# Cross attention in a decoder layer: keys and queries laid out by a turn through DRAM instead of block products

**Profile.** The page is one execution under the profiler, slowest core; times in us unless marked ns, Lnnn a source line. Parts: engine busy times, 40 slices in busy tenths (PEclk is TensorE's granted clock), DMA queues, the critical chain, the costliest instruction groups (busy, mean ns, idle before and its releaser), DMA issues. The chain is left out here.

```text
span 1415.5 us, 28664 instructions
## 1 busy us (share of the span) xinstructions
PE 1260.8 (89%) x9931; PEld 998.8 (71%) x9931; DVE 1007.8 (71%) x3422; ACT 586.9 (41%) x1106; POOL 642.0 (45%) x510
## 2 busy tenths in 40 slices
PE   5999999999869999999999999999999945899993
PEld 2566666666547777787877878878778734799992
DVE  6879888987646878878788787887878742344441
ACT  2323333333223554545545455554555422244441
POOL 1335454545444435434564645646365541344442
PEclk9999999999988999999999999999999977999997
DMA  4999900000000120212212221122212248744444
GB/s 131 214 208 214 211 0 1 0 1 1 1 26 22 59 71 16 73 63 69 73 38 82 75 72 61 51 82 71 76 33 68 74 157 302 207 79 78 81 65 116
DMA packets 83107, 117.53 MB, mean 83 GB/s; under 512 B 9097, under 2 KB 70486, under 8 KB 82902
## 3 DMA queue, kind: packets, MB, share of 16 engines
q1 hardware_dynamic: 62454, 94.06, 23.6%
q0 software_dynamic: 12304, 14.10, 6.0%
q10 hardware_dynamic: 8208, 7.53, 1.9%
HBM read 81.53 MB, written 64.09 MB: 103 GB/s over the span
## 5 line engine op out<-in xcount | busy, mean ns | idle before, releaser
L1312 DVE CUSTOM_DVE_ANT_0 scored<-psum_c,bias_row 100x362 f32<-100x362 f32 x512 | 261.5, 530 | 76.1 <-issue 71.6
L1142 ACT ACTIVATE probs<-psum_c 121x800 f32<-121x800 f32 (+1 forms) x192 | 161.1, 839 | 83.4 <-PE psum_c L982 82.0
L956 PE MATMUL psum_c<-keys,qb_hi 128*100 128x362 f32 x512 | 175.0, 368 | 12.4 <-DVE row_max L1312 9.6
L1976 POOL DMA_INDIRECT acc_scratch<-y,x x57 | 88.0, 1543 | 142.3 <-DMA acc_scratch<-y,x 111.5
L1230 POOL TENSOR_TENSOR rstd_c<-var_eps_c,neg_half_c 100x1 f32<-100x1 f32 x32 | 17.9, 559 | 280.6 <-DVE var_eps_c L1272 280.6
L979 PE MATMUL psum_c<-shift,shift_w 116*121 116x400 f32 (+1 forms) x384 | 141.4, 368 | 0.7 <-DVE shift L1321 0.7
L286 PE MATMUL psum_m<-u_t,w_in 128*128 128x400 f32 x320 | 130.3, 540 | 6.9 <-DVE acc L525 6.7
L981 PE MATMUL psum_c<-qb_hi,keys 128*121 128x400 f32 (+1 forms) x384 | 134.0, 349 | 0.0
L982 PE MATMUL psum_c<-qb_lo,keys 128*121 128x400 f32 (+1 forms) x384 | 132.9, 346 | 0.0
L1223 POOL TENSOR_TENSOR qb_hi<-q_hi,block 128x800 fp32r<-128x800 f32 x64 | 97.6, 1548 | 65.1 <-DVE q_lo L1299 65.1
L956 PEld LDWEIGHTS psum_c<-keys,qb_hi 128*100 128x100 f32 x512 | 82.6, 166 | 55.7 <-DVE row_max L1312 42.3
(11 more groups left out here) (225 smaller groups left out, 3158.8 us busy)
## 6 DMA issues: line engine op xcount, KB each, us to landing
slot_scratch<-in_empty SPq DMA_DIRECT2D x3, 8643.0 KB, 89.2
w_f<-split_scratch SPq DMA_DIRECT2D x8, 2048.0 KB, 17.5
ctx_raw<-in_ctx_t SPq DMA_DIRECT2D x32, 361.0 KB, 4.6
ws_raw<-in_w SPq DMA_DIRECT2D x16, 512.0 KB, 5.9
split_scratch<-ws_hi SPq DMA_DIRECT2D x16, 512.0 KB, 2.8
split_scratch<-ws_lo SPq DMA_DIRECT2D x16, 512.0 KB, 4.4
x<-slot_scratch ACTq DMA_DIRECT2D x57, 129.0 KB, 2.5
x_res<-in_x SPq DMA_DIRECT2D x8, 400.0 KB
```

The lines of the kernel that those rows point to most:

```text
L956: pe.matmul(psum[0:L, KV + (h + 1) % 2, 0:CP], qb_hi[p][:, g, j * L:(j + 1) * L], keys[p][:, g, :], start=True, stop=True).then_inc(pe_max, 1)
L1142: act.activation(probs[pr][0:rows, c, :].rearrange("p (a b) -> p a b", a=2), psum[0:rows, SCORE + 2 * (i % 2):SCORE + 2 * (i % 2) + 2, 0:H ...
L1312: dve.tensor_tensor_reduce(out=scored[h % 2][:], in0=psum[0:L, KV + (h + 1) % 2, 0:CP], in1=bias_row[:], scale=1.0, scalar=-3e38, op0=ALU. ...
```

**Starting point.**

| | us |
|---|---|
| median of 3 runs (1416.58 to 1420.75) | 1420.74 |
| the profiled execution | 1417.31 |
| its span in the profile | 1415.5 |
| TensorE busy (matmuls) | 1260.8 (89%) |
| VectorE busy | 1007.8 (71%) |
| GpSimd busy | 642.0 (45%) |
| ScalarE busy | 586.9 (41%) |

**Task.**

```python
x = x + mamba2(layernorm(x), ...)
x = x + cross_attention(layernorm(x), ctx, ctx, mask, Wq, Wk, Wv, Wo)
x = x + mixture_of_experts(layernorm(x), Wg, W1, W2)     # 8 experts, top 2

def cross_attention(queries, keys, values, mask, Wq, Wk, Wv, Wo):   # 16 heads of DK = 16
    q = einsum('bsd,hdk->bhsk', queries, Wq)              # 32 x 16 x 100 x 16
    k = einsum('bsd,hdk->bhsk', keys, Wk)                 # 32 x 16 x 361 x 16
    v = einsum('bsd,hdk->bhsk', values, Wv)
    attn = einsum('bhsk,bhtk->bhst', q, k) / sqrt(DK)
    attn = where(mask == 0, -inf, attn)
    o = einsum('bhst,bhtk->bhsk', softmax(attn), v)       # heads side by side: 256
    return einsum('bse,de->bsd', o, Wo)
```

**Modification.** The products with the 0/1 pattern go. The high and low parts of keys and queries are stored to two scratch tensors in DRAM and loaded back in another layout: heads in pairs, and on 96 partitions the three terms that are summed, 32 rows for each (high key by high query, low key by high query, high key by low query). A pair's queries lie block-wise in 256 columns, of which 200 are used; the rest is zeroed once. A score tile then takes one matmul for each of its two pairs of heads, and `shift` last. The maxima use the same two tiles, one matmul for each head as before. To make room for the turn, keys and queries are projected two sequences ahead instead of one; values and maxima stay one ahead. The roundings of keys and queries take one instruction where there were two or four. The reductions no longer have a small memset in front that held their waits.

```diff
...
+PAIRS, PL = NH // 2, 2 * DK
+TERMS = 3
+QW = 256
...
-        q_hi = sb("q_hi", [P, KD, 2, L], F32R)
-        q_lo = sb("q_lo", [P, KD, 2, L])
-        qb_hi = pair("qb_hi", [P, NG, HG * L], F32R)
-        qb_lo = pair("qb_lo", [P, NG, HG * L], F32R)
-        keys = pair("keys", [P, NG, CP], F32R)
+        q_hi = sb("q_hi", [P, KD, L], F32R)
+        q_lo = sb("q_lo", [P, KD, L], F32R)
+        k_hi = sb("k_hi", [P, KD, CP], F32R)
+        k_lo = sb("k_lo", [P, KD, CP], F32R)
+        keys = pair("keys", [TERMS * PL, PAIRS, CP], F32R)
+        queries = pair("queries", [TERMS * PL, PAIRS, QW], F32R)
...
+        TURNS = TERMS + 2 * TERMS
+        KEY_TERM = (0, 1, 0)
+        QUERY_TERM = (0, 0, 1)
...
-        max_t = psum[0:NH, SCORE, HG * L:HG * L + L]
+        def q_psum():
+            return psum[:, MISC, 0:KD * L].rearrange("p (k l) -> p k l", k=KD)
+        max_t = psum[0:NH, O, NG * L:NG * L + L]
+        def score_pairs(banks):
+            return banks.rearrange("p (j q) -> p j q", q=QW)[:, :, 0:2 * L]
...
+            def store_turn(m, p):
+                n = at(m, p)
+                if has(m, p, -2):
+                    sp.wait_ge(kq_in[p], 16 * TURNS * m)
+                sp.wait_ge(v_klo, KD * (n + 1))
+                for term, src in enumerate((k_hi, k_lo)):
+                    sp.dma_start(key_turn[p, term].rearrange("(k q) c -> q k c", q=P), src[:].bitcast(F32)
+                                 ).then_inc(k_out, 16)
+                sp.wait_ge(v_q, n + 1)
+                for term, src in enumerate((q_hi, q_lo)):
+                    sp.dma_start(query_turn[p, term].rearrange("(k q) l -> q k l", q=P), src[:].bitcast(F32)
+                                 ).then_inc(q_out, 16)
+            def load_turn(m, p):
+                n = at(m, p)
+                if has(m, p, -2):
+                    sp.wait_ge(pe_score, STEPS * (n - 1))
+                sp.wait_ge(k_out, 32 * (n + 1))
+                for i in range(TERMS):
+                    sp.dma_start(keys[p][PL * i:PL * (i + 1)].bitcast(F32),
+                                 key_turn[p, KEY_TERM[i]].rearrange("(r i) c -> i r c", i=PL)).then_inc(kq_in[p], 16)
+                sp.wait_ge(q_out, 32 * (n + 1))
+                for i in range(TERMS):
+                    for j in range(2):
+                        rows = slice(PL * i + DK * j, PL * i + DK * (j + 1))
+                        sp.dma_start(queries[p][rows, :, j * L:(j + 1) * L].bitcast(F32),
+                                     query_turn[p, QUERY_TERM[i]].rearrange("(r j d) l -> j d r l", j=2, d=DK)[j]
+                                     ).then_inc(kq_in[p], 16)
+            for n in range(2):
+                sp.wait_ge(act_chi, n + 1)
+                sp.wait_ge(p_clo, n + 1)
+                load(1, n)
+                store_turn(0, n)
+                if n == 0:
+                    sp.wait_ge(p_zero, 2)
+                load_turn(0, n)
...
-                if has(m, p, 3):
-                    m1, p1 = after(m, p, 1)
-                    sp.wait_ge(act_chi, at(m1, p1) + 1)
-                    sp.wait_ge(p_clo, at(m1, p1) + 1)
-                    load(*after(m, p, 3))
+                if has(m, p, 4):
+                    m2, p2 = after(m, p, 2)
+                    sp.wait_ge(act_chi, at(m2, p2) + 1)
+                    sp.wait_ge(p_clo, at(m2, p2) + 1)
+                    load(*after(m, p, 4))
+                if has(m, p, 2):
+                    store_turn(*after(m, p, 2))
+                    load_turn(*after(m, p, 2))
...
-                if has(m, p, -1):
-                    pe.wait_ge(v_max, n * NH)
+                if n >= 2:
+                    pe.wait_ge(v_max, NH * (n - 1))
+                if n == 1:
+                    pe.wait_ge(act_v, NC)
...
+                if c < 2 and n == 0:
+                    pe.wait_ge(v_klo, c + 1)
+                elif c < 2 and has(m, p, 1):
+                    pe.wait_ge(v_klo, KD * (n + 1) + c + 1)
+                elif c < 2:
+                    pe.wait_ge(v_max, NH * n)
...
-                    if h % 8 == 0:
-                        pe.wait_ge(p_qb, 4 * n + 1 + h // 8)
                     if h == 0:
-                        pe.wait_ge(v_klo, KD * (n + 1))
-                    if h < 2:
+                        pe.wait_ge(kq_in[p], 16 * TURNS * (m + 1))
+                    if h < 2 and n == 0:
+                        pe.wait_ge(v_klo, 2 * KD)
+                    elif h < 2:
                         pe.wait_ge(act_v, NC * n + 2 + h)
                     else:
                         pe.wait_ge(v_max, NH * n + h - 1)
-                    g, j = h // HG, h % HG
-                    pe.matmul(psum[0:L, KV + (h + 1) % 2, 0:CP], qb_hi[p][:, g, j * L:(j + 1) * L],
-                              keys[p][:, g, :], start=True, stop=True).then_inc(pe_max, 1)
+                    r, j = h // 2, h % 2
+                    pe.matmul(psum[0:L, KV + (h + 1) % 2, 0:CP], queries[p][:, r, j * L:(j + 1) * L],
+                              keys[p][:, r, :], start=True, stop=True).then_inc(pe_max, 1)
...
-                    pe.wait_ge(act_exp, STEPS * n)
+                    pe.wait_ge(act_o, n)
...
-                    out = psum[0:rows, SCORE + 2 * (i % 2) + half, 0:HG * L]
+                    out = psum[0:rows, SCORE + 2 * (i % 2) + half, :]
                     cols = slice(start, start + rows)
-                    pe.matmul(out, shift_w[:, g, cols], shift[p][:], start=True, stop=False)
-                    pe.matmul(out, keys[p][:, g, cols], qb_hi[p][:, g, :], start=False, stop=False)
-                    last = pe.matmul(out, keys[p][:, g, cols], qb_lo[p][:, g, :], start=False, stop=True)
+                    for j in range(2):
+                        pe.matmul(out[:, QW * j:QW * (j + 1)], keys[p][:, 2 * g + j, cols],
+                                  queries[p][:, 2 * g + j, :], start=j == 0, stop=False)
+                    if i == 0 and half == 0:
+                        pe.wait_ge(v_shift, n + 1)
+                    last = pe.matmul(score_pairs(out), shift_w[:, g, cols],
+                                     shift[p][:].rearrange("k (j l) -> k j l", j=2), start=False, stop=True)
...
+                project_k(0, 1)
+                norm_transposes(0, 1)
+                project_q(0, 1)
...
-                if nxt:
-                    project_k(*nxt)
-                    norm_transposes(*nxt)
+                aft = after(m, p, 2) if has(m, p, 2) else None
+                if aft:
+                    project_k(*aft)
+                    norm_transposes(*aft)
                 scores(m, p, 0)
-                if nxt:
-                    project_q(*nxt)
+                if aft:
+                    project_q(*aft)
                 scores(m, p, 1)
                 if nxt:
                     project_v(*nxt, 0)
                     project_v(*nxt, 1)
                 if prv:
-                    o_transposes(*prv, bool(nxt))
+                    o_transposes(*prv, bool(aft))
...
-                    for half in HALVES:
-                        last = act.copy(keys[p][half, 2 * k + (half.start > 0), :], psum[half, KV + k, 0:CP])
-                    last.then_inc(act_khi, 1)
+                    n = at(m, p)
+                    act.wait_ge(pe_k, KD * n + k + 1)
+                    if has(m, p, -1):
+                        act.wait_ge(k_out, 32 * n)
+                    act.copy(k_hi[:, k, :], psum[:, KV + k, 0:CP]).then_inc(act_khi, 1)
             def queries_high(m, p):
                 n = at(m, p)
                 act.wait_ge(pe_q, n + 1)
                 if has(m, p, -1):
-                    act.wait_ge(p_qb, 4 * n)
-                for half in HALVES:
-                    for dst in HALVES:
-                        last = act.mul(q_hi[dst, :, int(half.start > 0), :], q_psum(half), 0.25)
-                last.then_inc(act_qhi, 1)
+                    act.wait_ge(q_out, 32 * n)
+                act.mul(q_hi[:], q_psum(), 0.25).then_inc(act_qhi, 1)
...
-            def block_queries(m, p):
-                n = at(m, p)
-                pool.wait_ge(v_q, n + 1)
-                if has(m, p, -2):
-                    pool.wait_ge(pe_score, STEPS * (n - 1))
-                for src, dst in ((q_hi, qb_hi), (q_lo, qb_lo)):
-                    for k in range(KD):
-                        rows = src[:, k, :, :]
-                        if src is q_hi:
-                            rows = rows.bitcast(F32)
-                        pool.tensor_tensor(dst[p][:, 2 * k:2 * k + 2, :].rearrange("p g (j l) -> p g j l", l=L),
-                                           rows.unsqueeze(2).to_broadcast([P, 2, HG, L]),
-                                           block4[:].unsqueeze(1).unsqueeze(3).to_broadcast([P, 2, HG, L]), ALU.mult
-                                           ).then_inc(p_qb, 1)
...
-                    for half in HALVES:
-                        other = HALVES[half.start == 0]
```

(147 more changed lines are left out.)

**Forecast.** It took TensorE as the attention stage's limit: 2.1 us saved in each of 32 sequences (67 us), less 12 for the first sequence's DRAM stores and loads and 8 for crowded queues, gave 47 us, so 1,374 us, range 1,345 to 1,412.

**Effect.** New time over old: 0.9347, so faster.

The changed kernel takes 1326.23 us (median of 4 runs, 1320.29 to 1326.84) against 1420.36 us before: a ratio of 0.9347, with a 95% interval of 0.9322 to 0.9371. It is 94 us faster, twice what was forecast. Its profiled span is 1324.3 us.

What follows compares the result with a forecast made beforehand.

Steps and rivals of the forecast that it cites:

- term for waits: TensorE before the transposes of the previous output: a 0.55 us wait for the low queries goes, saving 0.5 us a sequence.
- off the path: GpSimd's block products: their removal was counted as no gain.
- The columns: Score tiles on TensorE: each drops from 0.56 to 0.43 us, saving 0.13 x 12 = 1.6 us a sequence.
- The last maxima: Second half of the maxima: VectorE and TensorE answer each other there, so no gain was counted.
- The turn: Stores and loads through DRAM: about 12 us a sequence, with about 14 us available, so they should just hide.
- The 18 us that the prediction feared: DRAM stores and loads on shared engines take 18 us, maxima wait some 4 us a sequence, about 1,490 us; slower 0.14.
- The fill: Time until the first sequence's maxima are done: its DRAM stores and loads can't hide, costing 12 us once.
- The crowded queues: DMA queues: 8 us more taken off the saving for crowding.

**Why the prediction was wrong in size.**

The direction was right, and so was the price of the columns. The gain was twice what was forecast (94 us in place of 47), and 1,326 us lies below the stated range of 1,345 to 1,412.

**The main cause, and where it was mis-sized.** A larger part of the gain came from waits of TensorE that went away than from columns that it no longer computes. With the columns put back alone the kernel took 1367.3 us (41 us more than the changed kernel). With the roundings cut into pieces again and the GpSimd products put back it took 1391.6 us (65 us more). The two don't add up to the gain, since columns and pieces partly fill the same waits: before the query projection the columns alone add 0.26 us a sequence, the pieces alone 0.58, and all together 0.57. With the columns, pieces, products and memsets all put back the kernel took 1417.2 us. So the columns are worth 41 us alone and 26, memsets included, on top of the rest; pieces and products are worth 65 us alone and 50, memsets included, on top of the columns.

The prediction counted 51 us for columns and 16 for waits. The step that failed is its term for waits: it read one wait of 0.55 us before the output transposes in one sequence, took 0.5 us for every sequence, and put all other waits at nothing. A sequence became 3.26 us shorter, of which the columns alone bring back 1.40; the other 1.86 us are waits. By the starts of TensorE's matmuls some 0.97 us of them lay before the output transposes, 0.3 before the query projection and 0.5 at the first row maxima. The term had three faults:

- The sequence that it read was a short one. Of 22 such waits in the trace before, 13 are about as short, the others 0.9 to 1.5 us (1.51 in the sequence ahead); together they are 17.5 us, 0.80 on average.
- The rounding of the keys went from four instructions to two on ScalarE and on VectorE, which stood in the diff and not in the sum. With only the keys in pieces again the kernel took 1353.4 us (27 us more): ScalarE is late with the transposed norm, and TensorE waits before the query projection. With the queries in pieces too it took 1369.1 us (43 us more).
- The GpSimd products were called off the path. Put back alone they cost 5 us, but with the pieces there as well, as in the kernel before, 22 us (1391.6 against 1369.1 us): VectorE then starts the maxima late, and TensorE waits for the first row maxima. While the products run, VectorE's scaling of the norm takes 1.72 us in place of 0.41 and a scaling of 100x16 elements takes 1.08 in place of 0.23. The trace before shows both long rows; the prediction didn't ask why 16 elements in each row take a microsecond.

The pieces fit the Trainium skill, "VectorE: DVE Perf Modes", section "Rules for kernel authors", which advises, for chained VectorE operations, to keep down their number rather than their semaphores. VectorE's traces agree: an instruction for the low keys takes 532 ns on 64 partitions and 532 on 128, so two halves cost twice the whole. The products fit the Trainium skill, "Trainium Architecture — The Big Picture", section "What this means for kernel authors": VectorE and GpSimd share a pair of SBUF ports, under an exclusive lock. The traces agree: the two scalings end 0.03 to 0.15 us after a GpSimd product does, and the three instructions that read PSUM and were compared don't slow down (the scaling of the mixed values takes 0.42 us beside the products and without them).

**The columns.** The forecast was 0.13 us for each of 12 tiles. A tile took 0.42 us after and 0.55 us with the columns put back, so the size was right; put back alone, the columns cost 1.40 us in a sequence and not 1.56.

**The last maxima.** The prediction said that in the second half of the maxima VectorE and TensorE wait for each other in turn, and that nothing is gained there. That held: the stretch took 4.66 us before and 4.64 after. Of the first maxima it said nothing, and there some 0.5 us a sequence were gained.

**The turn.** The forecast was that it takes 12 us, has 14, and just hides. It took about 10.3 us from the first issue to the last landing, had 13.6, and landed 2.9 us ahead of its use. TensorE waited for it once, in the first sequence. The 18 us that the prediction feared did not come.

**The fill.** The first sequence's turn was forecast to cost 12 us once; the fill grew by 9.5. TensorE waited 6.7 us for that turn, and projected the second sequence during a part of it.

**The crowded queues.** The prediction took 8 us off for them, and this was wrong too. Context loads landed in 6.7 us in place of 4.6 and the engines were 0.77 busy in place of 0.20, but in the middle of the block no computing engine shows a wait for a DMA.

The account: the loop over the sequences gained 104 us in place of 67, the fill cost 9.5 in place of 12, the queues nothing in place of 8. With the columns, the products, the pieces and the memsets all put back, the kernel took 1417.2 us against 1417.8 before (ratio 0.9992, interval 0.9964 to 1.002). So the turn, the 96 rows and the longer lead by themselves bring no gain that was measured. Rather, the equality flatters them: put back, the query pieces took 0.45 us a sequence less than before, which shortened the loop by some 12 us, so an exact put-back would come out about that much slower than the kernel before (an estimate from 0.39 us a sequence). By the diff the new layout is what did away with the extra columns, the products and the cut roundings; whether the memsets needed it was not tried, nor how much they were worth alone.

**What to carry to other kernels.**

Where the limiting engine is 94% busy, read its waits over many iterations and not at one place, and all of them: here the one that was read at 0.55 us was 0.80 on average, and two others were not read. Then ask for each wait which chain on the other engines ends in it, and count every instruction of that chain that the change touches. An engine can be off the path by its own output and still sit on it, through the instructions of its neighbour that it slows.

**What the runs showed of the hardware.**

- A rounding on 64 partitions takes as long as one on 128: ScalarE's key rounding took 457 ns for 64x362 and 462 for 128x362, VectorE's query remainder 363 ns for 64x200 and 367 for 128x200.
- A VectorE tensor-scalar instruction from SBUF to SBUF that meets one of GpSimd's products in progress lasts until that product ends: 1,719 ns in place of 410, and 1,084 to 1,157 in place of 234 for 16 elements a row. Which of the two begins first counts: with the products put back alone, the norm scalings that began 0.16 us ahead of a product took 405 ns (14 of 26), those that began up to 0.07 us after it 1,609. In the kernel before, they began 0.05 us ahead and waited all the same.
- Single costs don't add up: products and pieces cost 5 and 43 us alone and 65 together, since each took slack that the other needed; columns cost 41 us and these two 65, but all of them, memsets included, 91, since columns and pieces fill the same waits.
- The busiest queue moved 88,432 packets more, 2,764 a sequence, with TensorE 498.5 of 500 us busy beside it. Its mean packet took 71 ns of an engine (50.6% of 16 x 1324.3 us over 150,886), against 86 before; its packets were smaller, 1,125 bytes on average against 1,506.
